# Earlier pivots by block minima, step matrices on ScalarE alone, and five search rounds behind the graph layer

### What is the reference?

```python
h = (x_flat @ W_gat).reshape(M, HEADS, NUM_EXPERTS)
a_src = (h * att_src).sum(-1); a_dst = (h * att_dst).sum(-1)
e = jax.nn.leaky_relu(a_src[src] + a_dst[dst], negative_slope=0.2)
e_max = jax.ops.segment_max(e, dst, num_segments=M)
ee = jnp.exp(e - e_max[dst])
denom = jax.ops.segment_sum(ee, dst, num_segments=M)
alpha = ee / (denom[dst] + 1e-16)
msg = h[src] * alpha[:, :, None]
agg = jax.ops.segment_sum(msg, dst, num_segments=M)
...
scores = _layernorm(agg, ln_gamma, ln_beta).reshape(M, HEADS, NUM_EXPERTS).mean(1)
topk_s, topk_i = jax.lax.top_k(scores, TOP_K)
```

### Which lines change?

The block minima replace the first keys: when the step with distance 64 is done, each block of 64 holds the keys that it will hold at the end, and its minimum is its first key. They are taken there, and their copy to the row below is sent then. After one more exchange step VectorE prepares the differences (`pivot_steps`), does the last five exchange steps, and then the 16 counts. ScalarE alone makes the 32 step matrices, as signs, in two buffers in turn; VectorE makes none. TensorE adds the constant part with two products 256 columns wide for each matrix instead of 16 that are 32 wide for every second one. The gathered blocks of search rounds 2 to 6 get buffers of their own, round 7 takes round 2's. Rounds 0 to 2 stay in the attention's iterations 2, 4 and 6; rounds 3 to 7 are done by VectorE after part 0's graph layer, before part 1's recurrence, and ScalarE starts part 1's recurrence behind them. GpSimd waits for no later round before the early gathers.

```diff
@@ -153,7 +153,7 @@
         rowx=late([6,20]).rearrange("p (s k) f -> p s k f",s=2); crow=late([4,20]).rearrange("p (s k) f -> p s k f",s=2); fixr=late([2,ROW])
         fixw=late([4,4]).rearrange("p (s k) f -> p s k f",s=2); dst0=late([2,ROW]); cT=late([5,2*P]); cM=late([2*P+1]); cS=late([2*P+1]); same=late([RC])
         ends2=bump(A0,G0)([NT,ROW])
-        axs=bump(AX0,W0); land=[axs([RC]),axs([RC])]
+        axs=bump(AX0,W0); axl=bump(A0,A0+3*RC); axg=bump(C0+4096,C0+4096+2*RC); land=[axs([RC]),axs([RC]),axl([RC]),axl([RC]),axl([RC]),axg([RC]),axg([RC])]; land.append(land[2])
         axs=bump(AX0,W0); stp=[axs([1024],BF16),axs([1024],BF16)]; iov=axs([1024],I32); cnt=axs([16,31]); iovf=axs([1024]); step_i=axs([32],I32); half_f=axs([32]); ones_b=axs([P],BF16); dphh=axs([32],BF16); dplh=axs([32],BF16)
         axs=bump(AX0,W0); early_b=[axs([CW,ROW]),axs([CW,ROW])]
         strm=bump(C0,D0); adx=strm([RC,4]); rch=strm([NB*CW,ROW]).rearrange("p (s c) f -> p s c f",s=NB)
@@ -368,10 +368,11 @@
                     if part and k==k0+5: spills(8,9)
                 if part==0:
                     sort_moves(2*XL+1-moved[0])
+                    sp.dma_start(pvp[1:P,:],pv[0:P-1,:]).then_inc(s_sl,16)
+                    sp.wait_ge(s_sd,2*XL+2)
                     sp.dma_start(keys2,K[0]).then_inc(s_ks,16)
-                    sp.dma_start(pvp[1:P,:],pv[0:P-1,:]).then_inc(s_ks,16)
                     sp.dma_start(ep_d[0:1].unsqueeze(0),zrow[:,:]).then_inc(s_ep,16)
-                    sp.wait_ge(s_ks,32)
+                    sp.wait_ge(s_ks,16)
                     with nc.allow_non_contiguous_dma(reason="one word per row"):
                         sp.dma_start(prevk[1:P,0:1],keys_d[0:PA-CA].rearrange("(p c) -> p c",c=CA)[:,CA-1:CA]).then_inc(s_fr,16)
                         sp.dma_start(prevk[:,1:2],keys_d[PA-1:NE-1].rearrange("(p c) -> p c",c=CB)[:,0:1]).then_inc(s_fr,16)
@@ -483,8 +484,8 @@
             G.iota(step_i,pattern=[[-1024,32]],base=0,channel_multiplier=0).then_inc(s_mc,1)
             pool.wait_ge(s_i2,1)
             for r in range(8):
-                if r>=2: pool.wait_ge(s_lu,r-1)
-                rows=land[r%2].rearrange("p (t w) -> p t w",w=64)
+                if 2<=r<5: pool.wait_ge(s_lu,r-1)
+                rows=land[r].rearrange("p (t w) -> p t w",w=64)
                 for u in range(32):
                     t=32*r+u
                     G.indirect_dma_start(out=rows[:,u,:],out_offset=None,in_=keysb,in_offset=bass.IndirectOffsetOnAxis(ap=idx2[:,t:t+1],axis=0)).then_inc(s_ln[r%2],16)
@@ -493,7 +494,7 @@
             for l in range(2):
                 pool.wait_ge(s_tst[l],stored)
                 lk(G.tensor_tensor(spare[:,:],spare[:,:],spare[:,:],ALU.add))
-            pool.wait_ge(s_lu,8)
+            pool.wait_ge(s_lu,2)
             for j in range(NCA):
                 if j>=2: pool.wait_ge(s_spl[j%2],16*(j//2))
                 for c in range(CW):
@@ -782,14 +783,15 @@
                     mm(PS[7][:,0:ROW],ones_f[0:D,:],gw[0:D,:]).then_inc(s_gwc,1)
                     for c in range(32):
                         b=c//2
-                        pe.wait_ge(s_sa if c%2 else s_sp,b+1)
+                        pe.wait_ge(s_sa,c+1)
                         if c%2==0 and b>=8: pe.wait_ge(s_sq,b-7)
+                        o8=PS[b%8][:,(c%2)*256:(c%2)*256+256].rearrange("p (u k) -> p u k",k=32)
+                        mm(o8,ones_b,dphh.unsqueeze(1).broadcast_to((P,8,32)),True,False)
+                        mm(o8,ones_b,dplh.unsqueeze(1).broadcast_to((P,8,32)),False,False)
                         for u in range(8):
-                            k=8*(c%2)+u; o=PS[b%8][:,k*32:(k+1)*32]; w=stp[c%2][:,u*P:(u+1)*P]
-                            if c%2:
-                                mm(o,ones_b,dphh,True,False); mm(o,ones_b,dplh,False,False)
-                            mm(o,w,dphh if c%2 else dph[:,:],c%2==0,False)
-                            r=mm(o,w,dplh if c%2 else dpl[:,:],False,True)
+                            o=o8[:,u,:]; w=stp[c%2][:,u*P:(u+1)*P]
+                            mm(o,w,dphh,False,False)
+                            r=mm(o,w,dplh,False,True)
                         r.then_inc(s_sm,1)
                     pe.wait_ge(s_sq,16)
                     pe.wait_ge(s_w2,16*9)
@@ -954,7 +956,9 @@
                     A.activation(lst[:,3,h],lst[:,2,h],ACT.Exp,scale=-0.5).then_inc(s_lb,1)
             for part,(t0,t1) in enumerate(PARTS):
                 xn,xTa=xnp[part],xTp[part]; k0,k1=t0//8,t1//8
-                if part: recurrence(1)
+                if part:
+                    act.wait_ge(s_lu,8)
+                    recurrence(1)
                 norm_act(part,twice=True)
                 if part==0: act.wait_ge(s_fw,16*10)
                 for g in range(k0,k1):
@@ -976,10 +980,10 @@
                 norm_act(part)
                 if part==0:
                     act.wait_ge(s_mc,2)
-                    for c in range(1,32,2):
-                        act.wait_ge(s_sp,1)
-                        if c>=3: act.wait_ge(s_sm,c-1)
-                        A.activation(stp[1],iovf,ACT.Sign,bias=half_f[:,c:c+1]).then_inc(s_sa,1)
+                    act.wait_ge(s_sp,1)
+                    for c in range(32):
+                        if c>=2: act.wait_ge(s_sm,c-1)
+                        A.activation(stp[c%2],iovf,ACT.Sign,bias=half_f[:,c:c+1]).then_inc(s_sa,1)
                     log_and_exp()
                 with act.Fori(t0//4,t1//4) as i:
                     def step(fn,*names):
@@ -1148,9 +1152,12 @@
                         src[0]=1-src[0]
                 elif k==len(NET):
                     assert src[0]==0
-                    lk(V.tensor_scalar(pvi[:,:],K[0].bitcast(I32).rearrange("p (j k) -> p j k",k=64)[:,:,0],14,2*M-1,ALU.logical_shift_right,ALU.bitwise_and))
-                    lk(V.tensor_copy(pv[:,:],pvi[:,:]))
                     V.tensor_copy(rowbase[:,:],rowp_f[:,:]).then_inc(s_sd,1)
+            def block_firsts():
+                assert NET[at[0]-1]==("x",64,0)
+                lk(V.tensor_reduce(fsh[:,:],K[src[0]].rearrange("p (j k) -> p j k",k=64),AX.X,ALU.min))
+                lk(V.tensor_scalar(pvi[:,:],fsh[:,:].bitcast(I32),14,2*M-1,ALU.logical_shift_right,ALU.bitwise_and))
+                V.tensor_copy(pv[:,:],pvi[:,:]).then_inc(s_sd,1)
             def steps_of(place):
                 for _ in range(place[0]): sort_step()
             dve.wait_ge(s_key,1)
@@ -1253,8 +1260,8 @@
                 lk(V.tensor_tensor(cnt,v[:,:,1:32],startp[:,ts].unsqueeze(2).broadcast_to((P,16,31)),ALU.is_le))
                 lk(V.tensor_reduce(r2[:,ts],cnt,AX.X,ALU.add))
                 V.scalar_tensor_tensor(out=r1[:,ts],in0=v[:,:,0],scalar=32.0,in1=r2[:,ts],op0=ALU.mult,op1=ALU.add).then_inc(s_sq,1)
-            def pivots():
-                dve.wait_ge(s_ks,32)
+            def pivot_steps():
+                dve.wait_ge(s_sl,16*(2*XL+1))
                 V.memset(dpv[:,0:1],1.0)
                 lk(V.tensor_tensor(dpv[:,1:32],pv[:,1:32],pvp[:,1:32],ALU.subtract))
                 lk(V.tensor_copy(pvi[:,:],dpv[:,:]))
@@ -1266,13 +1273,10 @@
                 V.tensor_scalar(dplh,dpl[:,:],0.5,None,ALU.mult)
                 dve.wait_ge(s_mc,2)
                 lk(V.tensor_scalar(fsh[:,:],step_i,pv[:,0:1],None,ALU.add))
-                lk(V.tensor_scalar(half_f,fsh[:,:],-1.0,0.5,ALU.mult,ALU.add))
-                for c in range(0,32,2):
-                    if c>=2: dve.wait_ge(s_sm,c-1)
-                    V.tensor_scalar(stp[0],iov,fsh[:,c:c+1],None,ALU.is_ge).then_inc(s_sp,1)
-                    if c>=4: pivots_counted((c-4)//2)
-                for b in (14,15): pivots_counted(b)
-                dve.wait_ge(s_sq,16)
+                V.tensor_scalar(half_f,fsh[:,:],-1.0,0.5,ALU.mult,ALU.add).then_inc(s_sp,1)
+            def pivots():
+                for b in range(16): pivots_counted(b)
+                dve.wait_ge(s_sq,16); dve.wait_ge(s_ks,16)
                 lk(V.tensor_scalar(r1[:,:],r1[:,:],-32.0,0.0,ALU.add,ALU.max))
                 V.tensor_copy(idx2[:,:],r1[:,:]).then_inc(s_i2,1)
             def keys_apart():
@@ -1284,8 +1288,11 @@
             used=[0]; landed=[0,0]
             def search_round():
                 r=used[0]; used[0]+=1; n=32
-                landed[r%2]+=16*n; dve.wait_ge(s_ln[r%2],landed[r%2])
-                t=n*r; ts=slice(t,t+n); v=land[r%2].rearrange("p (t w) -> p t w",w=64)
+                landed[r%2]+=16*n
+                if r<3: dve.wait_ge(s_ln[r%2],landed[r%2])
+                if r==3:
+                    for b in range(2): dve.wait_ge(s_ln[b],4*16*n)
+                t=n*r; ts=slice(t,t+n); v=land[r].rearrange("p (t w) -> p t w",w=64)
                 below(t,n,64,v,v,r3)
                 lk(V.tensor_scalar(r2[:,ts],r1[:,ts],64.0,None,ALU.mult))
                 V.tensor_tensor(endp[:,ts],r2[:,ts],r3[:,ts],ALU.add).then_inc(s_lu,1)
@@ -1334,7 +1341,9 @@
```

(14 more changed lines are left out.)

### What does the profiler show before the change?

One profiled execution on the slowest core, in us unless ns is written; L12 is line 12 of the kernel. 1 busy time (PEld: TensorE's weight loads), 2 busy tenths in 40 slices (PEclk: granted clock), 3 DMA queues, 4 the chain that ended last, 5 costly groups with the idle time before them and its releaser, 6 DMA issues.

```text
span 4775.1 us, 71177 instructions
## 1 busy us (share of the span) xinstructions
PE 2409.5 (50%) x28242; PEld 1756.6 (37%) x28242; DVE 2311.2 (48%) x5012; ACT 1178.7 (25%) x2661; POOL 2758.4 (58%) x2858
## 2 busy tenths in 40 slices
PE   4678867738876888877886000042424242422000
PEld 3566752226664767732665000031313131311000
DVE  8887776887772444445775000133333332322336
ACT  2244333324432444334453000010101010110000
POOL 0000000017747777777777777777777777775775
PEclk8799978858978989978897555555555555555555
DMA  2011115420019111144112100121212121211222
GB/s 81 6 46 64 56 38 116 98 40 25 25 24 46 23 34 27 29 89 93 17 17 39 35 2 2 50 65 46 67 41 71 41 71 41 65 34 47 53 53 77
DMA packets 336137, 226.12 MB, mean 47 GB/s; under 512 B 190639, under 2 KB 293904, under 8 KB 333392
## 3 DMA queue, kind: packets, MB, share of 16 engines
q1 hardware_dynamic: 240688, 176.31, 15.0%
q0 software_dynamic: 90304, 37.48, 6.4%
q10 hardware_dynamic: 4896, 8.92, 0.7%
HBM read 136.08 MB, written 86.40 MB: 47 GB/s over the span
## 4 chain that ended last, share of the span: by engine, by line
POOL 52%; issue 18%; DVE 15%; PE 10%; DMA 2%; ACT 2%; SPq 0%; DVEq 0%; ACTq 0%; POOLq 0%
POOL arena L515 22%; POOL arena L500 20%; PE bank L529 10%; POOL edge_dst_terms L507 5%; POOL arena L525 5%; DVE arena L1118 2%; DVE arena L1117 1%; DMA sort_exchange<-arena 1%; DVE arena L1129 1%; DVE arena L1124 1%; DVE arena L1128 1%; DMA arena<-sort_exchange 1%; DVE arena L1424 1%; DVE arena L1429 1%; DVE arena L1123 0%
## 5 line engine op out<-in xcount | busy, mean ns | idle before, releaser
L529 PE MATMUL bank<-arena 64*64 64x64 f32 (+11 forms) x25734 | 2106.9, 286 | 1672.9 <-ACT arena L1016 1177.1
L529 PEld LDWEIGHTS bank<-arena 64*64 64x64 f32 (+5 forms) x25734 | 1483.5, 160 | 2278.4 <-ACT arena L1016 1250.3
L515 POOL DMA_INDIRECT arena<-node_table,arena x1088 | 1033.2, 950 | 331.7 <-issue 331.7
L500 POOL DMA_INDIRECT arena<-node_table,arena x960 | 945.4, 985 | 292.9 <-issue 292.4
L490 POOL DMA_INDIRECT arena<-sorted_keys,key_block_idx x256 | 253.8, 991 | 462.1 <-DVE key_block_idx L1277 384.4
L480 POOL IOTA arena<- 128x1024 int32 x1 | 1.0, 989 | 661.3 <-DVE h_res L1209 661.3
L1018 ACT ACTIVATE bank<-bank 128x512 f32<-128x512 f32 x32 | 18.6, 582 | 1409.5 <-DVE bank L1496 1409.5
L1488 DVE COPY arena<-arena 128x4 f32<-128x4 f32 x32 | 5.9, 185 | 646.8 <-DMA arena<-node_table,arena 646.3
L525 POOL DMA_INDIRECT arena<-sums_sorted,arena x256 | 262.5, 1026 | 79.2 <-issue 77.7
L529 PE MATMUL bank<-ident,arena 128*128 128x128 f32 (+2 forms) x1792 | 241.1, 306 | 126.7 <-ACT arena L996 77.0
L507 POOL DMA_INDIRECT edge_dst_terms<-arena x256 | 248.6, 971 | 83.4 <-issue 83.4
(11 more groups left out here) (395 smaller groups left out, 2780.1 us busy)
## 6 DMA issues: line engine op xcount, KB each, us to landing
arena<-expert_gates SPq DMA_DIRECT2D x64, 512.0 KB, 7.4
arena<-node_table,arena POOLq DMA_INDIRECT x2048
sums_sorted<-arena SPq DMA_DIRECT2D x32, 768.0 KB, 3.3
expert_out<-arena SPq DMA_DIRECT2D x64, 256.0 KB, 2.5
arena<-expert_out SPq DMA_DIRECT2D x16, 1024.0 KB, 5.7
sort_exchange<-arena SPq DMA_DIRECT2D x14, 1024.0 KB, 5.3
early_rows<-arena SPq DMA_DIRECT2D x15, 768.0 KB
arena<-early_rows SPq DMA_DIRECT2D x15, 768.0 KB, 4.3
```

The costliest lines, as they stand in the source:

```text
L500: G.indirect_dma_start(out=early_b[j%2][:,c,:],out_offset=None,in_=tbl, in_offset=bass.IndirectOffsetOnAxis(ap=gidx[:,j*CW+c:j*CW+c+1],axi ...
L515: G.indirect_dma_start(out=rch[:,j%NB,c,:],out_offset=None,in_=tbl, in_offset=bass.IndirectOffsetOnAxis(ap=gidx[:,CA+j*CW+c:CA+j*CW+c+1],a ...
L529: mm=lambda o,a,b,st=True,sp_=True: nc.tensor.matmul(o,a,b,start=st,stop=sp_,skip_group_check=True)
```

### How fast was the old version?

| what | value |
|---|---|
| time, median of 3 runs | 4777.56 us (4767.51 to 4779.78) |
| the profiled execution's time / its span | 4776.91 us / 4775.1 us |
| busy: PE / DVE / ACT / POOL (GpSimd) | 2409.5 / 2311.2 / 1178.7 / 2758.4 us |
| search gathers, L490, x256 | first starts at 1056.0, last at 1386.6 |
| early gathers, L500, x960 | first starts at 1432.8, last at 2669.6 |
| destination terms, L507, x256; late gathers, L515, x1088 | 248.6; 1033.2 us busy |
| first instruction of part 0's attention on PE (chain) | 1059.3 |
| store of the end positions, L397 (SyncE) | issued at 1457.4 |
| first spill of early rows, L353 (SyncE) | issued at 1518.5, 21.5 us to issue |

### Faster or slower?

New time over old: 0.9931, so faster.

The kernel after takes 4746.17 us (median of 3 runs, 4739.02 to 4746.73) against 4777.56 us before: a ratio of 0.9931, 95% interval 0.9917 to 0.9945, or 31.4 us less by the medians. The profiled execution was the quickest of the three (4739.02 us, span 4737.1 us) and is 38.0 us shorter than the one before (span 4775.1 us). The traces explain these 38 us; the 7 us between this execution and the other two belong to runs without a trace.

A forecast was written before the change was run, and what follows sets the result against it. DVE, PE and ACT bound the kernel up to 1432.8 us, then GpSimd's unbroken gathers. Pivots 12 us, four rounds 27.6 and the eighth 3 give together 42 us, none given back: 4736 us, range 4718 to 4757.

The forecast's parts named there:

- The main cause: From 1432.8 us GpSimd's gathers follow without a wait; the change is worth what it moves the node table store forward, 42 us.
- The rival view: Experiments' theory B: GpSimd's search gather start decides the end; pivots only about 4746 us, rounds only 4778; no chance given.
- Pivots, started earlier and with ScalarE alone making the matrices: Between sort and search gathers: matrices start near 1003, take 37.4 us; indices at about 1044 instead of 1056, 12 us.
- Four search rounds taken out of the attention's loop: Attention: two iterations with one round take 41.3 us, without 34.4; a round costs 6.9, four leave, 27.6 us.
- The eighth round: Normalisation behind the attention: the round leaves it, 3 us.
- nothing is given back later: After the table store: end positions stored near 1440, first spill near 1530, buffer needed near 1556; no gain comes back.
- The way to a slower kernel: Early gathers: moved rounds delay end positions and spills, GpSimd stands still over 56 us; about 4792 us, chance slower 0.02.

### Why was the prediction right, and where its terms were off?

The forecast was 4736 us, with a range of 4718 to 4757 and a chance of 0.93 that the kernel gets faster. Measured: 4746.17 us, 31.4 us less than before where 42 were forecast.

**The main cause held.** GpSimd issues its gathers without a break from the moment that part 0's node table is stored, so the kernel gets shorter by what that store comes forward, less what the gathers behind it lose. In the profiled executions the first early gather moved from 1432.8 to 1389.9 us (42.9 us), the span from 4775.1 to 4737.1 us (38.0 us); 6.3 us were lost among the early gathers and 1.5 won behind them. The rival view, that the start of the search gathers decides, was taken apart on the chip: with the new pivots alone the search gathers start as early as after the whole change (1036.2 us) and the kernel takes 4760.3 us; with the rounds moved alone they start at 1059.7, later than before, and it takes 4761.0 us. The halves are worth 15.5 and 14.8 us beside a kernel before of 4775.8 us, and add to nearly the whole.

**Pivots, started earlier and with ScalarE alone making the matrices: forecast 12 us, measured 17.1.** From the last 11 sort steps to the first search gather 58.2 us pass instead of 75.3. Two durations were too long. The matrices were put at 1.17 us each, half the time of a pair before and the duration of one alone (1.16); but back to back, ScalarE makes one every 1.06 us, so 34 us and not 37.4. And the pivots' DMA was counted at 5.3 us, the time that it took behind the store of the sorted keys. Issued ahead of it, it took 2.9 us in the kernel with pivots at the end of the sort; in the kernel after, VectorE does not wait for it at all. With ScalarE's matrices and that DMA order, but pivots at the end of the sort, 6.2 of the 17.1 us remain; the other 10.9 come from taking them as block minima, six sort steps earlier.

**Four search rounds taken out of the attention's loop: forecast 27.6 us, measured 18.6.** This is the term that was most off: that an iteration without a round takes 17.2 us, as in part 1. The attention of part 0 went from 332.4 to 313.8 us. In the eight iterations from 1192 to 1336 us four took 17.2 us at a granted clock of 1.00, and four 18.6 to 18.8 us at 0.91, because TensorE fell to 1.2 GHz for a part of them, though it had idled for the same 2.5 us in quick and slow ones: 6.2 us in all, most of the 9 that are missing. Another 1.6 us are the last iteration's: 17.3 us at 0.90, where it had taken 15.7 at 1.00. In the three other kernels with moved rounds, too, four of these eight iterations took 18.6 to 18.8 us, so it is no accident of one execution; the price to take was the mean, 18.0 us. The price of a round itself was read rightly as more than its 5.1 us of instructions: the iteration behind a round has a granted clock of 0.78 and takes 20.9 us. That the clock makes the difference is read from these stretches, in which VectorE is busy for the same 12.52 us; no run held the clock fixed, and why it falls in some iterations only is open.

**The eighth round, taken out of the normalisation behind the attention: forecast 3 us, measured 5.4.** Normalisation, projection and table store went from 41.8 to 36.4 us. Of this, 3.8 us are the round as it was counted: it occupied VectorE for 5.7 us before (1406.14 to 1411.8), beside which ScalarE's squares of 1.9 us ran hidden. The other 1.6 us are one piece of the graph layer's projection: in the chain after, seven pieces of 1.6 us each on TensorE follow that point, and before there were eight, since VectorE did not empty the banks during the round: TensorE idled for 7.05 us, up to 1412.22, until VectorE's copy released it.

**That nothing is given back later: wrong by 6.3 us.** The forecast looked at the right waits: the end positions are stored at 1441.2 (forecast 1440), and no gather waits for a spill. What it left out is that VectorE's comparison, with both its inputs in SBUF, holds up GpSimd's gather. Before, seven rounds did this to search gathers, which had over 40 us to spare; now five gathers of the bottleneck take 2.3 to 2.9 us instead of 0.95. From first to last early gather 1243.2 us pass instead of 1236.9, 1246.7 with the moved rounds alone, and 1236.9 with the pivots alone. The trace before could have priced this: of the 12 early gathers that began during one of part 1's normalisation instructions (128x2048, inputs in SBUF), 10 took 1.9 to 2.8 us. With the comparisons and sums of these rounds done twice, ten of ten comparisons lengthened a gather and none of the ten sums did. The Trainium skill, page "SBUF — State Buffer", section "SBUF: two separate sides", says that VectorE and GpSimd share a pair of ports by an exclusive lock. By the same section, a VectorE operation with two SBUF inputs takes it against a GpSimd operation that reads SBUF, and whichever starts first holds it for the whole instruction. The trace agrees, as each of these gathers ends 0.8 us behind the comparison's end. Five gathers do not fit the order: they began 0.01 to 0.03 us behind a comparison's start and were not held up.

**The way to a slower kernel that the forecast named** (GpSimd stands still over 56 us, waiting until its buffer of gathered rows is spilled to HBM) did not occur, but it is near. With the moved rounds doubled, which put part 1 off by about 25 us, GpSimd waited 12.1 us for the eighth spill, issued at 2134.1 and free at 2147.4. In the kernel after, that spill is issued at 2105.2 and, if it too needs 13 us, lands near 2119, while GpSimd asks for the buffer near 2137: some 18 us are left, an estimate from these rows. Before, the spill was issued at 2116.1 and asked for near 2174.

Of the 10 us between forecast and median, then, the terms up to the table made almost no net error (42 forecast, 42.9 measured, 1.8 of them by chance ahead of the change). That is luck: pivots and eighth round gave 7.5 us more than forecast, and the rounds in the loop 9 less. The early gathers cost 6.3 us, and the rest is within the 7.7 us by which the three executions differ.

### What carries over to other kernels?

When one engine issues without a break from some point to the end, count what comes before that point as gain, and then look at what the other engines do beside the unbroken part: work moved "off the critical path" onto another engine can still lengthen instructions of the bottleneck, and 6.3 us of the 24 were given back so. The trace before shows what such work costs, wherever it already lies beside the bottleneck's instructions. Where moved work delays a later stage, follow every queue in program order up to the buffers of the bottleneck; here the eighth spill, not the first, is the next limit. Take the price of an instruction in a back-to-back row from such a row, and not from one in which it alternates with another engine.

### What did the runs show of the hardware?

- A gather that GpSimd begins more than 0.1 us into a VectorE comparison of 128x2048 with two SBUF inputs (2.29 us) lasts until 0.8 us behind its end: 1.9 to 2.9 us instead of 0.95, by how much of the comparison is left. All 15 comparisons beside the early gathers, five in the kernel after and ten with the rounds doubled, did this. The five gathers that began within 0.03 us of a comparison's start took 0.94 or 0.95 us.
- Beside a sum of 128x2048 (`tensor_reduce`, one SBUF input) or a `tensor_tensor` with an input in PSUM no early gather was lengthened, before or after. But one SBUF input is no safeguard: of the early gathers that began during a `tensor_scalar` of 128x512 from SBUF to SBUF (0.4 to 0.7 us), 10 of 13 before and 12 of 12 after lasted 1.1 to 1.3 us, and they ended 0.8 to 0.9 us behind it.
- An activation of 128x1024 lasts 1.16 us alone; 32 that follow each other in the kernel after take 33.98 us, 1.06 us each.
- A small DMA (pivots, 16 KB) took 5.34 us issued behind the store of 1 MB of keys (kernel before) and 2.88 us ahead of it (pivots at the end of the sort, signs by ScalarE), each in one execution.
- In the same loop with the same instructions TensorE's granted clock was 1.00 in some iterations and 0.91 in others, which took 17.2 and 18.7 us, with 2.52 us of TensorE's idle time before its last piece in all eight; in the iteration behind a search round (5 us of VectorE work, during which TensorE ran dry) it was 0.78.
